# The v projection of a graph-attention and LSTM kernel: three fp32r passes of 128 columns in place of plain fp32 products

**Profiler page.** The page is one execution under the profiler, slowest core; times in us unless marked ns, Lnnn a source line. Parts: engine busy times, 40 slices in busy tenths (PEclk is TensorE's granted clock), DMA queues, the critical chain, the costliest instruction groups (busy, mean ns, idle before and its releaser), DMA issues.

```text
span 508.5 us, 10858 instructions
## 1 busy us (share of the span) xinstructions
PE 458.2 (90%) x3629; PEld 381.4 (75%) x3644; DVE 416.4 (82%) x1015; ACT 374.3 (74%) x764; POOL 122.6 (24%) x171
## 2 busy tenths in 40 slices
PE   6788999999999979979989999899999899999881
PEld 3566788887878766657989588887779895889870
DVE  3889999999999987467777899777998577997675
ACT  1466788888888897766667867788766888666874
POOL 2755454444544322110000204000204002021004
PEclk9899999999999999999999999999999899999895
DMA  5502211121112110100000000002000010000022
GB/s 151 178 11 92 77 64 63 64 64 63 62 62 76 68 45 28 37 0 0 2 1 1 1 1 2 0 1 84 0 0 0 0 49 34 0 0 0 0 82 84
DMA packets 10834, 19.66 MB, mean 39 GB/s; under 512 B 1584, under 2 KB 2480, under 8 KB 10800
## 3 DMA queue, kind: packets, MB, share of 16 engines
q1 hardware_dynamic: 8496, 15.03, 8.9%
q10 hardware_dynamic: 2304, 4.20, 2.2%
HBM read 10.83 MB, written 4.19 MB: 30 GB/s over the span
## 4 chain that ended last, share of the span: by engine, by line
PE 44%; DVE 22%; ACT 22%; issue 9%; ACTq 1%; POOL 1%; DMA 1%; DVEq 0%; SPq 0%; POOLq 0%
PE psum L1011 12%; PE psum L1013 8%; ACT k_or_gates L918 8%; PE psum L284 3%; DVE sc L635 3%; ACT out_sb L1110 3%; PE psum L344 3%; PE psum L351 3%; DVE fc L939 3%; PE psum L302 3%; ACT pr L462 2%; DVE cell L942 2%; ACT tanh_c L925 2%; PE psum L278 2%; PE psum L328 2%
## 5 line engine op out<-in xcount | busy, mean ns | idle before, releaser
L918 ACT ACTIVATE k_or_gates<-psum,b_lstm 128x256 f32<-128x256 f32 (+2 forms) x312 | 151.9, 560 | 22.6 <-PE psum L1013 13.3
L1011 PE MATMUL psum<-h_split,w_hi 128*128 128x256 f32 (+2 forms) x576 | 142.3, 313 | 13.8 <-ACT k_or_gates L918 10.5
L1011 PEld LDWEIGHTS psum<-h_split,w_hi 128*128 128x128 f32 x576 | 101.2, 193 | 19.5 <-ACT k_or_gates L918 12.5
L1013 PE MATMUL psum<-h_step_split,w_hi 128*128 128x256 f32 (+2 forms) x384 | 93.5, 315 | 4.0 <-DVE h_step_split L969 3.7
L1011 PE MATMUL psum<-h_split,w_lo 128*128 128x256 f32 (+2 forms) x288 | 87.6, 310 | 0.0
L925 ACT ACTIVATE tanh_c<-cell 128x512 f32<-128x512 f32 (+2 forms) x88 | 45.2, 514 | 50.7 <-DVE cell L942 33.5
L1013 PEld LDWEIGHTS psum<-h_step_split,w_hi 128*128 128x128 f32 x384 | 65.7, 189 | 9.6 <-DVE h_step_split L969 4.9
L1013 PE MATMUL psum<-h_step_split,w_lo 128*128 128x256 f32 (+2 forms) x192 | 58.5, 311 | 0.0
L1011 PEld LDWEIGHTS psum<-h_split,w_lo 128*128 128x128 f32 x288 | 55.7, 193 | 1.5 <-issue 0.2
L462 ACT ACTIVATE pr<-sc 128x512 f32<-128x512 f32 x64 | 38.8, 640 | 18.4 <-DVE sc L635 18.4
L1232 POOL TENSOR_TENSOR h_split<-h_all,h_split 128x512 fp32r<-128x512 f32 x8 | 13.0, 1629 | 162.9 <-DVE h_split L961 162.9
(11 more groups left out here) (92 smaller groups left out, 843.3 us busy)
## 6 DMA issues: line engine op xcount, KB each, us to landing
xt<-x_cols SPq DMA_DIRECT2D x16, 256.0 KB, 2.9
xr<-x_rows SPq DMA_DIRECT2D x16, 256.0 KB, 2.7
x_rows<-x ACTq DMA_DIRECT2D x16, 256.0 KB, 3.2
out<-out_sb SPq DMA_DIRECT2D x6, 512.0 KB, 2.6
out<-out_sb SPq DMA_DIRECT2D x4, 256.0 KB, 2.0
w_raw<-w_ih SPq DMA_DIRECT2D x3, 256.0 KB, 3.4
w_raw<-w_hh SPq DMA_DIRECT2D x3, 256.0 KB, 3.8
w_in<-w_ih SPq DMA_DIRECT2D x1, 256.0 KB, 4.4
```

Source lines behind the costliest of these rows:

```text
L918: nc.scalar.activation(gates[c][:, gate, 0:n], psum[:, BANK[c][gate], 0:n], ACT.Tanh if gate == GATE_G else ACT.Sigmoid, bias=b_lstm[:, p ...
L1011: return nc.tensor.matmul(shaped(bank, slot)[:, batches], weights, h_view(h_split[c][:, x_part], slot)[:, batches], **flags)
L1013: return nc.tensor.matmul(bank, weights, h_step_split[c][:, x_part, 0:n], **flags)
```

**Old kernel.**

| quantity | before |
|---|---|
| median of 3 runs | 509.74 us (509.14 to 509.75) |
| profiled execution | 510.42 us, span 508.5 us |
| TensorE matmul (PE) busy | 458.2 us, 90% |
| VectorE (DVE) busy | 416.4 us, 82% |
| ScalarE (ACT) busy | 374.3 us, 74% |
| GpSimd (POOL) busy | 122.6 us, 24% |
| mean granted TensorE clock over the span | 0.977 of 2.4 GHz |

**Computes.**

```python
qkv = x @ W                                     # 128 -> 3 * 128, fp32
q, k, v = split into 4 heads of 32
scores = q @ k.T / sqrt(32) + mask(adj)         # per batch and head
out = softmax(scores) @ v
x = layernorm(x + out)
h = relu(adj @ (x @ Wg0 + bg0)); h = relu(adj @ (h @ Wg1 + bg1))
for p in 1..4: h at every p-th node = last state of an LSTM over windows of p nodes
x = layernorm(x + h)
```

**Patch.** The low and high parts are now made of all 384 weight columns, q, k and v. From iteration 3 on, each of v's four products is three fp32r passes: a batch's 128 columns of x, in the high or the low part, are held, and 128 columns of weights, high or low, are streamed. GpSimd's split of the next group waits for v, which now reads the parts too, where it waited for k.

```diff
-            wqk_parts = s1("wqk_parts", [D, 2, 2 * D], F32R)
+            wqkv_parts = s1("wqkv_parts", [D, 2, 3 * D], F32R)
...
-                def values(m, to):
+                def values(it, m, to):
+                    at = slice(2 * D, 3 * D)
                     for b in range(GB):
-                        mm = nc.tensor.matmul(to[:, b * D:(b + 1) * D], xt[:, m % 2, b * D:(b + 1) * D],
-                                              wq[:, 2 * D:3 * D], start=True, stop=True)
+                        of = slice(b * D, (b + 1) * D)
+                        if not in_parts(it):
+                            mm = nc.tensor.matmul(to[:, of], xt[:, m % 2, of], wq[:, at], start=True, stop=True)
+                            continue
+                        for n, (w_part, x_part) in enumerate(((0, 0), (1, 0), (0, 1))):
+                            mm = nc.tensor.matmul(to[:, of], x_parts[:, x_part, of], wqkv_parts[:, w_part, at],
+                                                  start=(n == 0), stop=(n == 2))
                     mm.then_inc(v_mm, 1)
...
-                nc.vector.tensor_copy(wqk_parts[:, 0, :], wq[:, 0:2 * D]).then_inc(wqk_hi_done, 1)
-                dve.wait_ge(wqk_hi_done, 1)
-                nc.vector.tensor_tensor(wqk_parts[:, 1, :], wq[:, 0:2 * D], wqk_parts[:, 0, :].bitcast(F32),
-                                        ALU.subtract).then_inc(wqk_split, 1)
+                nc.vector.tensor_copy(wqkv_parts[:, 0, :], wq[:]).then_inc(wqkv_hi_done, 1)
+                dve.wait_ge(wqkv_hi_done, 1)
+                nc.vector.tensor_tensor(wqkv_parts[:, 1, :], wq[:], wqkv_parts[:, 0, :].bitcast(F32),
+                                        ALU.subtract).then_inc(wqkv_split, 1)
...
                 def split_x(g, m):
 
                     pool.wait_ge(xt_in[m % 2], slot_dmas(g, m) + 16)
-                    pool.wait_ge(k_mm, g)
+                    pool.wait_ge(v_mm, g)
```

More of the change, by code:

```diff
@@ L149, in adjacent_residual_kernel @@
             w_hi_done, w_split = sem("w_hi_done"), sem("w_split")
-            x_hi_done, x_split, wqk_hi_done, wqk_split = sem("x_hi_done"), sem("x_split"), sem("wqk_hi_done"), sem("wqk_split")
+            x_hi_done, x_split, wqkv_hi_done, wqkv_split = sem("x_hi_done"), sem("x_split"), sem("wqkv_hi_done"), sem("wqkv_split")
             q_mm, k_mm, v_mm = sem("q_mm"), sem("k_mm"), sem("v_mm")
@@ L301, in projection @@
                     for n, (w_part, x_part) in enumerate(((0, 0), (1, 0), (0, 1))):
-                        mm = nc.tensor.matmul(to, wqk_parts[:, w_part, at], x_parts[:, x_part, :],
+                        mm = nc.tensor.matmul(to, wqkv_parts[:, w_part, at], x_parts[:, x_part, :],
                                               start=(n == 0), stop=(n == 2))
@@ L309, in queries @@
                     if isinstance(it, int) and it == FIRST_SPLIT:
-                        pe.wait_ge(wqk_split, 1)
+                        pe.wait_ge(wqkv_split, 1)
                     if in_parts(it):
@@ L373, in body @@
                         _, m, to = turn("v")
-                        values(m, to)
+                        values(it, m, to)
                     if holds(it, 2):
```

**Outcome.** The edit cost 1.2% of the run time.

The changed kernel takes 515.11 us (median of four runs, 512.81 to 517.45) against 509.44 us before (four runs, 508.39 to 509.75). The ratio is 1.0115, with a 95% interval of 1.008 to 1.0149: the change costs 1.1%, some 4.1 to 7.6 us. The profiled execution of the changed kernel is the slowest of its four, 517.45 us with a span of 515.6 us. Busy time of TensorE rose from 458.2 to 467.4 us and that of its weight loads from 381.4 to 389.6; the other engines moved by at most 0.5 us.

A forecast was written before the change was run, and what follows sets the result against it. It took the chain of waits through v's products, with TensorE nearly always busy, to bound the first stage: 1.7 us more in each of 13 iterations adds 22 us, giving 531 us, between 510 and 537.

The forecast's parts named there:

- v lies on the path: In the first stage, the iteration gains or loses nearly in full what v does on TensorE; 13 of 16 groups affected.
- the price of a narrow pass: v's fp32r passes of 128 columns on TensorE: likelier 0.23 us each, v 2.8 us against 1.05, 22 us more.
- The middle case: v's passes held by their weight load at 0.117 us: v 1.4 us, 0.35 us more, about 5 us in all.
- The way to the other side: v's narrow passes keep the wide rate, loads hidden: v 0.75 us, 4 us back, 506 us; chance of faster 0.15.
- GpSimd's later split of x and the wider split of the weights: The split of x starts after v, but GpSimd has over two idle microseconds there; the weight split is done once.

**Why the prediction was right on the path and wrong on the size.**

The main cause of the measured outcome: v was four plain fp32 products, which are eight records with eight weight loads, and became twelve fp32r passes with twelve loads. Each load, before and after, puts 128 columns of x into the array, and the next one starts 0.112 us later (0.111 us before); the 128 columns of weights that a pass then streams take about half of that (an estimate, 0.056 us, at the 0.44 ns a column of the passes of 512 columns). So a pass cost no less than the record that it replaced, and there were four more: v took 1.44 us in place of 1.05. That 0.4 us stands in full in ten of the 13 iterations that use the fp32r parts of x, and the LSTM stage starts 4.77 us later, some 4.4 us of it from these iterations. With the passes alone undone, and the rest of the change kept, the kernel took 509.68 us against 509.69 before.

Point by point:

- **v lies on the path, and the iteration gains or loses nearly in full what v does: right.** v grew by 0.4 us and the iteration from 11.70 to 12.12 us, as VectorE, with little slack there, waited 0.46 us for v. It held the other way too: with v at 0.80 us (half of the held columns left out) an iteration took 11.48 us. The forecast counted all 13 iterations; the first two lost nothing and the third 0.25 us.
- **The step that failed is the price of a narrow pass.** The prediction took it as likelier that an fp32r pass of 128 columns loses the fp32r rate and costs 0.23 us, v 2.8 us, the kernel 22 us more and 531 us. It measured 0.119 us a pass, v 1.43 us and the kernel 515.11 us, 5.7 us more than before. No loss of rate of that size was there: when 64 columns were streamed in place of 128, v stayed at 1.40 us, and when 64 columns were held in place of 128, with all 128 streamed, a pass took 0.067 us. A quarter of the wide rate would have made that 0.23 us.
- **The middle case was the true one.** The prediction named it, a pass held by its weight load at the 0.117 us of the 256-column passes, 1.4 us for v and about 5 us in all, and gave it less weight than it deserved. That its number fits so well is in part luck. It was taken from passes whose streaming, 256 columns at 0.44 ns, happens to last as long as a load of 128 columns, and 13 iterations at 0.35 us come to nearly the same as the ten at 0.42 us and one at 0.25 us that were measured.
- **The trace of before had evidence for the middle case that the forecast didn't use.** The eight loads of v's own plain records, each of 128 columns with 128 streamed, start 0.111 us apart there (0.97 us for eight, less the last one's 0.19). The sixteen transposes of the probabilities, each again a load of 128 columns and 128 streamed, start at 99.45 us and end by the next product's start at 101.19, 0.109 us each. The Trainium skill, "TensorE: Matmul & The Clock Gate", section "LDWEIGHTS (loading the stationary operand)", gives a load time by the number of columns held, columns / 1.2 in ns; as an estimate by that page, 107 ns for 128 columns and 53 ns for 64. The traces agree but for some ns: loads start 0.112 us apart with 128 columns held and 0.060 us apart with 64. With 64 held, the streaming of 128 columns (an estimated 0.056 us) may set that distance as well; no run held 64 columns and streamed fewer.
- **The way to the other side, narrow passes with hidden loads at 0.06 us, did not occur,** as half of a load has no streaming to hide behind. The number of loads decides: the same three products for v as passes of 512 columns, three loads in place of twelve, brought the kernel to 507.54 us, 0.34% under the one before (with v's output in the wrong layout).
- **GpSimd's later split of x and the wider split of the weights cost nothing: right.** With v plain and both kept, the kernel took 509.68 us. GpSimd's pause behind the split shrank from 2.5 to 1.35 us and was not used up.
- **What stays open.** The stage that was changed lost 4.8 us; the medians differ by 5.7, with an interval of about 4.1 to 7.6. In the profiled execution a further 2.3 us arose in the LSTM stage, where the granted clock fell to 1.2 GHz in four stretches of TensorE's work and in the kernel before in two. The other profiled executions fit that: from the first LSTM product to the end of the span they took 287.5 and 287.7 us with one such stretch and 288.2 and 288.9 with two, beside 289.2 with two in the kernel before and 291.5 with four in the changed one. Whether the change has a hand in the number of stretches was not tried. A longer first stage alone doesn't bring them: the kernel with 64 streamed columns, whose LSTMs start 4.4 us later than before, has two, and took 514.22 us, 4.5 us over before.

**What to carry to other kernels.**

Price a matmul by its weight load as well as by its streamed columns: here loads of 128 four-byte columns followed each other 0.112 us apart, about as long as 256 fp32r columns take to stream. Before turning one plain fp32 product into three fp32r passes, count loads: four products here were eight records with eight loads and became twelve. At 128 streamed columns that lost 0.4 us of v's time, and at 512, with three loads in all, it gained 0.2 us. And to price a form that the trace lacks, look first for any operation in it that has the same load and the same streamed width, here the replaced records themselves and the transposes, before assuming that a rate changes.

**What the runs showed of the hardware that had not been expected.**

A narrow fp32r pass does not stream more slowly per column in any way that the runs could see: passes of 128 columns with 64 held followed each other 0.060 us apart, and at the 0.44 ns a column of the wide passes streaming alone would be 0.056 us, by estimate. With 128 columns held the distance is 0.111 to 0.112 us, no matter whether 64 or 128 columns are streamed, and whether the operation is an fp32r pass or a record of a plain fp32 product. So at this shape fp32r was no cheaper by the pass than plain fp32 was by the record. At 256 streamed columns the passes start 0.113 to 0.117 us apart, which is what the streaming takes and hardly more than a load; these runs don't tell which of the two sets it.
